# Neighbours along s by shifting DMAs for one more pair of rows

## The edit

Unit 8 (rows 26 and 27) joins `SHIFTED`; its matmul in `laplace` (t = 30) is gone, and three DMAs and a call of `add_near` come in. The condition under which units count as shifted is now their size. VectorE's calls from unit 6's end to unit 9's end are put in another order: `finish(6)` ahead of `add_x(8)`, `add_near(7)` and `finish(7)` right behind `neighbours(8)`, and the calls of units 8, 9 and 10 interleaved.

```diff
-LAP_AT = {2: 2, 1: 1}
+LAP_AT = {1: 1}
 LAP_FROM = 16
-SHIFTED = [u for u in range(NU) if UNITS[u].start < 26]
+SHIFTED = [u for u in range(NU) if SIZE[u] > 1]
...
             local_terms(7)
-            add_x(8)
             add_near(6)
             finish(6)
+            add_x(8)
             neighbours(8)
-
-            add_x(9)
-            neighbours(9)
-            points(8)
-            points(9)
-            local_terms(8)
-            local_terms(9)
-            add_x(10)
             add_near(7)
             finish(7)
+
+            add_x(9)
+            points(8)
+            neighbours(9)
+            local_terms(8)
+            points(9)
+            add_x(10)
+            local_terms(9)
+            neighbours(10)
+            points(10)
+            add_near(8)
             finish(8)
             finish(9)
-            neighbours(10)
-            points(10)
             add_x(11)
             local_terms(10)
             neighbours(11)
```

## The program it belongs to

```python
h = relu(x @ wi.T + 2*(x @ cA.T) @ cB.T + 2*(x @ eA[i].T) @ eB[i].T)    # i = itok[b]
y = x + h @ wo.T + 2*(h @ cA2.T) @ cB2.T + 2*(h @ eA2[i].T) @ eB2[i].T
lap_x = y[s, d-1] - 2*y + y[s, d+1]        # along d, reflected at the edges
lap_y = y[s-1, d] - 2*y + y[s+1, d]        # along s, reflected at the edges
out = y + zX[b]*lap_x + zY[b]*lap_y + zR[b]*y*(1 - y)
```

## The kernel as it stood

| | |
|---|---|
| time, median of 3 runs (lowest to highest) | 76.35 us (75.89 to 77.0) |
| the profiled execution's own time | 76.2 us |
| its span in the profile | 74.0 us |
| busy: TensorE (PE) | 69.5 us, 94% |
| busy: VectorE (DVE) | 49.6 us, 67% |
| busy: ScalarE (ACT) | 36.6 us, 50% |
| busy: GpSimd (POOL) | 21.9 us, 30% |
| busy from 66 to 70 us: PE, DVE, ACT, POOL | 4.00, 3.92, 1.85, 0.00 us |
| granted TensorE clock | full in all 40 slices |

### Profiler output for the unedited kernel

The page is one execution under the profiler, slowest core; times in us unless marked ns, Lnnn a source line. Parts: engine busy times, 40 slices in busy tenths (PEclk is TensorE's granted clock), DMA queues, the critical chain, the costliest instruction groups (busy, mean ns, idle before and its releaser), DMA issues. The chain is left out here.

```text
span 74.0 us, 1918 instructions
## 1 busy us (share of the span) xinstructions
PE 69.5 (94%) x630; PEld 66.4 (90%) x630; DVE 49.6 (67%) x146; ACT 36.6 (50%) x73; POOL 21.9 (30%) x44
## 2 busy tenths in 40 slices
PE   5999779999999999999999999999999999999960
PEld 5955569999999999999999999999989999999950
DVE  0009995850070399895974797288899886999880
ACT  0804387660335539533953395339476564764400
POOL 4306842474035008000800260035170807000000
PEclk9999999999999999999999999999999999999999
DMA  0999959999999899899999999999999474320512
GB/s 9 280 377 105 379 225 377 310 351 374 316 319 336 265 278 331 259 311 317 339 266 282 344 340 320 300 382 346 255 354 288 133 254 115 100 71 0 177 35 75
DMA packets 10777, 19.05 MB, mean 257 GB/s; under 512 B 1594, under 2 KB 2874, under 8 KB 10768
## 3 DMA queue, kind: packets, MB, share of 16 engines
q1 hardware_dynamic: 8784, 14.88, 58.8%
q0 software_dynamic: 1408, 3.46, 18.4%
q10 hardware_dynamic: 576, 0.59, 2.4%
HBM read 6.08 MB, written 2.10 MB: 110 GB/s over the span
## 5 line engine op out<-in xcount | busy, mean ns | idle before, releaser
L624 PE MATMUL bank<-xT,w_slot 128*128 128x128 f32 x256 | 33.7, 276 | 0.7 <-DVE w_slot L363 0.5
L631 PE MATMUL bank<-w,hT 128*128 x256 | 33.4, 275 | 0.0
L624 PEld LDWEIGHTS bank<-xT,w_slot 128*128 128x128 f32 x256 | 31.0, 192 | 1.2 <-issue 1.0
L631 PEld LDWEIGHTS bank<-w,hT 128*128 128x128 f32 x256 | 30.9, 192 | 0.2 <-issue 0.2
L346 ACT ACTIVATE hT<-bank 128x512 f32<-128x512 f32 x32 | 19.1, 597 | 20.8 <-PE bank L624 20.5
L286 POOL DMA_DIRECT2D near<-y x8 | 4.7, 592 | 31.3 <-DVE y L434 27.1
L333 ACT ACTIVATE q<-y,lin_far,neg_zr 128x128 f32<-128x128 f32 x26 | 11.6, 483 | 2.7 <-DVE y L434 2.7
L434 DVE TENSOR_TENSOR y<-bank,x_sb 128x512 f32<-128x512 f32 (+2 forms) x13 | 6.3, 483 | 9.6 <-PE bank L631 9.6
L465 DVE SCALAR_TENSOR_TENSOR local<-side,z_sb,point 128x128 f32<-128x128 f32 x31 | 9.1, 346 | 0.7
L456 DVE TENSOR_TENSOR point<-q,y 128x512 f32<-128x512 f32 (+2 forms) x12 | 5.9, 500 | 4.7 <-ACT q L333 4.6
L482 DVE SCALAR_TENSOR_TENSOR res<-far,z_sb,local 128x128 f32<-128x128 f32 x26 | 7.5, 347 | 0.2
(11 more groups left out here) (44 smaller groups left out, 33.0 us busy)
## 6 DMA issues: line engine op xcount, KB each, us to landing
w_slot<-w SPq DMA_DIRECT2D x28, 256.0 KB, 4.4
near<-y POOLq DMA_DIRECT2D x10, 252.0 KB, 4.7
xT<-in_xt SPq DMA_DIRECT2D x8, 256.0 KB, 4.5
x_sb<-in_xs SPq DMA_DIRECT2D x8, 256.0 KB, 4.3
out<-res SPq DMA_DIRECT2D x5, 256.0 KB, 4.5
near<-y POOLq DMA_DIRECT2D x6, 126.0 KB, 3.3
bw_sb<-in_bw SPq DMA_DIRECT2D x2, 256.0 KB, 3.6
a_sb<-in_a SPq DMA_DIRECT2D x2, 256.0 KB, 5.9
```

The costliest lines, as they stand in the source:

```text
L624: last = nc.tensor.matmul(h_bank[b % 2][:, c * S:(c + 1) * S], w1_slot[:, b % NS, c * P:(c + 1) * P], xT[:, b], start=True, stop=True)
L631: last = nc.tensor.matmul(acc, hT[:, b % NH, c], w2[:, bass.ds(e, 1), c * D:(c + 1) * D].rearrange("p a d -> p (a d)"), start=(c == 0), st ...
```

## A guess before measuring

VectorE was to set the end, reaching y of row 31 at 70.14 - 0.19 - 0.53 + 0.42 = 69.84 us (TensorE allows 69.6) and keeping 0.2 to 0.3 of TensorE's 0.5 us; forecast 76.15 us, range 75.6 to 76.8.

## Timing with the edit

The edit cost 1.7% of the run time.

The changed kernel took 77.91 us (median of 4 runs, 76.64 to 78.73) against 76.3 us before, beside it. The ratio is 1.017, with a 95% interval of 1.0091 to 1.0249: slower by about 1.3 us. A second set of runs, on another occasion, gave 77.35 against 76.08 us, ratio 1.0156 (1.0019 to 1.0294).

A forecast was written before the change was run, and what follows sets the result against it.

The forecast's parts named there:

- TensorE's saving: Ahead of row 31's hidden product: dropping the matmul along s of rows 26 and 27 takes about 0.52 us from TensorE.
- its earlier delivery: At the kernel's end: TensorE could deliver row 31 about 0.5 us sooner, allowing y of row 31 at 69.6 us.
- The added sum: On VectorE, for rows 26 and 27: one more sum of the two shifted copies, 0.42 us.
- The earlier finish of rows 22 and 23 fills the 0.53 us wait: VectorE's wait for TensorE before y of rows 26 and 27 gets filled; that y moves back some 0.4 us.
- the landings of rows 24 to 27: Shifting transfers issued by 62.5 and about 65.8 us, asked for near 64.2 and 68; median landing 68.6, expected quicker.
- VectorE's balance: At y of row 31: 70.14 - 0.19 - 0.53 + 0.42 = 69.84 us, keeping 0.2 to 0.3 us of the 0.5.
- The strongest other side: Copies of rows 26 and 27 land only at 68.6 us or later, VectorE stands still before the last rows; about 76.8 us.

## Afterwards

### Why the prediction was wrong

The forecast was 76.15 us, within 75.6 to 76.8; the kernel took 77.91 us, 1.7% more than before: inside the 2% that it called no change, but outside its range and on the other side.

**The main cause of the slower time was in no term of the sum: the last store lands late.** The prediction followed the chain up to the last row's final sum and its store, and took the stretch behind that sum as fixed: this step failed. With the change VectorE's program is one instruction longer, 193 recorded instead of 192. A fetch of 8 KB of instructions then falls on the moment in which the last store's data move, and one of that store's sixteen shares lands 0.64 to 0.80 us after the others. From the start of the final sum to the end it took 3.02 and 3.20 us in two profiles of the change, against 2.36 before. The kernel before, with nothing but one idle-time fill of a spare column added to VectorE, showed the same late share and took 1.0107 times as long (1.0034 to 1.0181). The changed kernel, with one semaphore wait fewer on VectorE and all its work in place, lost the late share and took 1.0029 times the time of before (0.9962 to 1.0096), where the change beside it took 1.0156. So the length of the program, not what the change computes or moves, costs 0.66 and 0.84 us by the two profiles and about 1.0 us by the times (76.08 us times the difference of the two ratios, 0.0127). The intervals of these two ratios overlap, so the late share is shown more surely than its size. Without it the kernel took 76.45 us, inside the forecast's range.

The Trainium skill, on the page "Runtime: NRT & Kernel Launch", section "Instruction fetch mechanics", says that each engine's sequencer fetches its next block of instructions through a DMA queue of its own while it runs the current one, and that crossing a block costs little that is not hidden. The trace agrees in so far as instructions arrive in queues apart from the data (q8 with packets of 16 KB, q14 with packets of 8 KB) while the engines compute; that each engine has its own is not shown. On the cost the measurement decides: here the end of the kernel grew by 0.66 and 0.84 us, on a store that ScalarE issues. That the fetch is VectorE's own was concluded from the kernels in which its instruction count alone was changed, by one up, one down and twelve up; the trace does not name the engine that a packet is for.

**A gain that was in no term either: the time outside the span.** An execution's own time, less its span, was 2.1 to 2.2 us wherever rows 26 and 27 stayed with TensorE and 1.8 to 1.9 us wherever they were copied by DMA. These 0.35 us helped the forecast by luck. In the executions compared, the changed kernel with one wait fewer had a mean span of 74.3 us against 73.7 before, so its work cost 0.5 us in the span, of which only 0.2 us show in the time. What the 0.35 us are was not tested. In the profiles a packet of 8 KB of instructions starts 1.5 to 1.8 us behind the end of the span where GpSimd's program is as before; where it is longer there is none, but one at 66 to 70 us instead.

**TensorE's saving came, its earlier delivery did not.** The prediction had 0.52 us less on TensorE, row 31 delivered about 0.5 us sooner, and VectorE taking over as the engine that sets the end. The matmuls along s at that place fell from 0.82 to 0.39 us, 0.43 less, and VectorE did set the end: TensorE's last output product was over at 71.73 us, and VectorE came to y of row 31 at 72.38. But from row 27's output product to the end of the last one TensorE took 8.89 and 8.50 us in the two profiles, against 8.22 before. It stood 0.76 and 0.37 us for row 29's hidden row, which ScalarE made behind q of rows 26 and 27, and that q waited for VectorE's late y. With the DMA copies in the order of before and one instruction taken off it took 7.78 us, 0.44 less than before.

**The added sum: right in size,** 0.42 us.

**"The earlier finish of rows 22 and 23 fills the 0.53 us wait": this step failed.** It took for granted that the copies of rows 22 and 23 had landed by then; the landings of rows 24 to 27 were estimated, theirs were not. VectorE stood 1.26 us for them in the first profile and 0.75 in the second, in front of y of rows 26 and 27. In the kernel before, the records put the last of their 48 shares at 62.83 us, later than the 62.4 us at which the new order asks for it, and that could have been seen. With the same step moved in the kernel before alone, one profile shows no wait at all, since the transfer had landed at 61.57 us; so its size differs from run to run. What makes it late is likely a fetch as well, this time of 16 KB: in the first profile one was under way from 62.52 to 63.46 us, and the one late share landed at 64.64, 1.7 us behind the other 47. Eleven profiles were taken of all the kernels. In the five in which such a fetch began before those 47 were down, the last share came 0.6 to 1.7 us behind them; in the six in which it began later, at most 0.2 us. No run moved this fetch on purpose, so it is not shown as the cause.

**VectorE's balance: wrong in sign.** The prediction had it 0.2 to 0.3 us ahead of before. The final sum came 1.28 and 0.88 us later in the two profiles, counted from row 27's output product: there the waits for copies (1.47 and 0.97 us) and the added sum of 0.42 us outweigh the 0.72 us of idle time that was filled. With rows 26 and 27 copied by DMA but the order of before, and the one instruction taken off, it came 0.53 us later, and the kernel took 1.0045 times as long (0.9994 to 1.0095). So even the part that was summed brought no gain; it costs little by itself. In the two profiles this delay is at least as large as that of the store; it is smaller over many executions, where the changed kernel without the late share had a mean span only 0.5 us above that of before.

**The strongest other side: the wrong pair and the wrong size.** It put the delay on the copies of rows 26 and 27 and the time at 76.8 us. VectorE did wait for them, but about 0.2 us, and the kernel came out 1.1 us above that time.

### What to carry to other kernels

Follow the chain to the end of the span, not to the last computation: a stretch in which no engine is busy can grow by more than the change was meant to bring. Compare the time outside the span too. When kernels that differ in little work differ by about a microsecond, compare the landing of the last stores and the packets of the instruction queues there, and test with one instruction more or fewer in idle time before blaming the work. An operation that waits for a transfer, put ahead of one that feeds other engines, needs the landing of that very transfer from the trace, and its worst share, not the median.

### What was not expected of the hardware

One fill of one column, run in idle time at the start, made the kernel 1.07% slower, and one semaphore wait fewer brought the changed kernel back from 1.0156 to 1.0029 of the time of before. A single packet of instructions (8 KB, 0.63 to 1.01 us in the six profiled executions where it met the last store) holds up one sixteenth of a transfer, which landed 0.64 to 1.05 us behind the rest, and thereby the whole of it. The Trainium skill says in "DMA: Bandwidth & Descriptors", section "Why a DMA increments its semaphore by 16 and not by 1", that only the full count of 16 means that all data have landed; the trace agrees, with fifteen shares down by 74.46 us, the sixteenth at 75.26, and SyncE, which waits for it, going on at 75.28.
